# Cross attention: pair sums reduced one slot later, and the steps that follow them moved with it

### What does this kernel compute?

```python
q = (Q @ Wq + bq).reshape(b, q_len, H, HD)          # H = 16 heads of HD = 8
k = (KV @ Wk + bk).reshape(b, kv_len, H, HD)
v = k
scores = jnp.einsum('bqhd,bkhd->bhqk', q, k) / jnp.sqrt(jnp.float32(HD))
attn = jax.nn.softmax(scores, axis=-2)
ctx = jnp.einsum('bhqk,bkhd->bqhd', attn, v).reshape(b, q_len, D)
return ctx @ Wo + bo
...
x = _layernorm(x + _L0_attn_ref(x, ...), axis=-1)
x = _layernorm(x + _L0_xattn_ref(ctx_1024, x, ...), axis=-1)
x = _layernorm(x + _L0_ffn_ref(x, ...), axis=-1)
```

### What was edited?

On DVE the reduction and the inversion of the pair sums go from one slot back to two. The scaling of the values on POOL and the weighted values on PE go from two to three, the output, the residual and the moments from three to four, the normalisation on ACT from seven to eight. Scores, maximum, subtraction, exponential and the addition of the pairs stay where they were. The drain is one slot longer and a new parameter `rush=1` does two of its slots inside the second slot of the next stage, so that the rest of the drain stays in the slots that it had.

```diff
--- before.py
+++ after.py
@@ -122,14 +122,22 @@
 class Part:
 
 
-    def __init__(self, early=None, halves=(), lag=0, parts=2 * G, groups=NG, body=None, prepare=None):
-        self.early, self.halves, self.lag, self.parts = early, halves, lag, parts
+    def __init__(self, early=None, halves=(), lag=0, parts=2 * G, groups=NG, body=None, prepare=None, rush=None):
+        self.early, self.halves, self.lag, self.parts, self.rush = early, halves, lag, parts, rush
         self.groups, self.body, self.prepare = groups, body, prepare or (lambda stage, g: None)
 
     def ahead(self, t):
 
         for n in range(t * self.parts // G, (t + 1) * self.parts // G):
             self.early(0, 0, n)
+
+    def drained(self, n):
+
+        if self.rush is None or n < self.rush:
+            return range(n, min(n + 1, self.lag))
+        if n == self.rush:
+            return range(n, min(n + 2, self.lag))
+        return range(n + 1, min(n + 2, self.lag))
 
     def slot(self, n):
         for half in self.halves:
@@ -155,8 +163,9 @@
                 other.prepare(i + 1, g)
             for t in range(G):
                 n = g * G + t
-                if before and n < before.lag:
-                    before.slot(before.groups * G + n)
+                if before:
+                    for k in before.drained(n):
+                        before.slot(before.groups * G + k)
                 for h, half in enumerate(part.halves):
                     half(g, g % 2, t)
                     if g + 1 < part.groups:
@@ -805,7 +814,7 @@
                     rinv[:, pp, :].unsqueeze(2).to_broadcast([P, H, HD]), ALU.mult).then_inc(c["vz"], 1)
 
             def halve(g, p, t):
-                if n := back(g, p, t, 2):
+                if n := back(g, p, t, 3):
                     scale_values(*n)
                 if n := back(g, p, t, 1):
                     gg, _, tt = n
@@ -816,10 +825,10 @@
                                             ev[:, :, 0, :], ev[:, :, 1, :], ALU.add).then_inc(c["paired"], 1)
 
             def rest(g, p, t):
-                if (n := back(g, p, t, 3)) and n[2] == G - 1:
+                if (n := back(g, p, t, 4)) and n[2] == G - 1:
                     pool_moments(nc, pool, sh, b, c, n[0], n[1])
 
-            return Part(early, (halve, rest), 3)
+            return Part(early, (halve, rest), 4, rush=1)
 
         @stage.on("tensor")
         def _(pe):
@@ -889,14 +898,14 @@
             def first(g, p, t):
                 if n := back(g, p, t, 0):
                     scores(*n)
+                if n := back(g, p, t, 4):
+                    output(*n)
+
+            def second(g, p, t):
                 if n := back(g, p, t, 3):
-                    output(*n)
-
-            def second(g, p, t):
-                if n := back(g, p, t, 2):
                     weigh(*n)
 
-            return Part(early, (first, second), 3)
+            return Part(early, (first, second), 4, rush=1)
 
         @stage.on("scalar")
         def _(act):
@@ -924,7 +933,7 @@
                         .then_inc(c["v"], 1)
 
             def first(g, p, t):
-                if n := back(g, p, t, 3):
+                if n := back(g, p, t, 4):
                     gg, _, tt = n
                     c.await_tile(act, "pv", gg, tt)
                     c.free_last(act, "out_done", gg, tt, 2)
@@ -933,7 +942,7 @@
                         .then_inc(c["oT"], 1)
 
             def second(g, p, t):
-                if n := back(g, p, t, 7):
+                if n := back(g, p, t, 8):
                     scalar_normalise(nc, act, sh, b, c, *n)
                 if n := back(g, p, t, 0):
                     gg, _, tt = n
@@ -944,7 +953,7 @@
                     c.free_last(act, "paired", gg, tt, 4)
                     nc.scalar.activation(pexp[:, tt, :], pe_in[:, tt % 2, :], ACT.Exp).then_inc(c["exp"], 1)
 
-            return Part(early, (first, second), 7)
+            return Part(early, (first, second), 8, rush=1)
 
         @stage.on("vector")
         def _(dve):
@@ -967,15 +976,15 @@
             def slot(g, p, t):
                 if n := back(g, p, t, 0):
                     vector_softmax_in(nc, dve, c, S, mx, pe_in, n[0], n[2])
-                if n := back(g, p, t, 3):
+                if n := back(g, p, t, 4):
                     gg, p2, tt = n
                     if tt == 0:
                         c.await_nth(dve, "xr", gg, 1, 1)
                     vector_residual(nc, dve, sh, b, c, gg, p2, tt, OUT[:, tt * D:(tt + 1) * D])
-                if n := back(g, p, t, 1):
+                if n := back(g, p, t, 2):
                     invert_sums(*n)
 
-            return Part(lambda g, p, part: None, (lambda g, p, t: None, slot), 3, prepare=prepare)
+            return Part(lambda g, p, part: None, (lambda g, p, t: None, slot), 4, prepare=prepare, rush=1)
 
         return stage
```

### Where does the old version spend its time?

One profiled execution on the slowest core, in us unless ns is written; L12 is line 12 of the kernel. 1 busy time (PEld: TensorE's weight loads), 2 busy tenths in 40 slices (PEclk: granted clock), 3 DMA queues, 4 the chain that ended last, 5 costly groups with the idle time before them and its releaser, 6 DMA issues.

```text
span 1647.2 us, 62636 instructions
## 1 busy us (share of the span) xinstructions
PE 1347.4 (82%) x26438; PEld 878.2 (53%) x26438; DVE 1224.6 (74%) x2581; ACT 1013.7 (62%) x1749; POOL 770.0 (47%) x1535
## 2 busy tenths in 40 slices
PE   5788888888867676776677779999999998998897
PEld 2445545555543443444344446666666666666685
DVE  2445655666455887888788869989989999999856
ACT  2465666776644554454566667777777777777645
POOL 2334544455435778777667653433443332332133
PEclk9799999999876888887555569999999999999979
DMA  7000000000000000000000000000000000000012
GB/s 197 2 3 2 3 3 3 3 3 3 2 2 20 16 16 17 20 16 16 1 1 1 1 1 3 3 3 3 3 3 10 16 16 22 16 16 16 3 34 70
DMA packets 28664, 24.22 MB, mean 15 GB/s; under 512 B 3676, under 2 KB 23906, under 8 KB 28386
## 3 DMA queue, kind: packets, MB, share of 16 engines
q1 hardware_dynamic: 28386, 20.21, 4.5%
HBM read 15.94 MB, written 4.19 MB: 12 GB/s over the span
## 4 chain that ended last, share of the span: by engine, by line
PE 36%; issue 22%; ACT 18%; POOL 16%; DVE 7%; SPq 0%; DMA 0%; POOLq 0%; ACTq 0%; DVEq 0%
PE keys_T L577 7%; ACT keys_pexp L662 5%; POOL gla_low L1108 4%; PE keys_E L473 3%; POOL gla_yg L1132 3%; ACT ffn_hqT L1825 3%; DVE cross_mx L338 2%; ACT keys_pT L644 2%; ACT xs L305 2%; PE keys_E L516 2%; PE ffn_OUT L1786 2%; POOL gla_sq L1125 2%; PE cross_O L875 2%; PE keys_O L584 2%; PE keys_S L319 1%
## 5 line engine op out<-in xcount | busy, mean ns | idle before, releaser
L644 ACT ACTIVATE keys_pT<-keys_T 128x512 f32<-128x512 f32 x256 | 152.5, 596 | 107.5 <-PE keys_T L577 104.2
L328 POOL TENSOR_SCALAR keys_spread<-keys_kT,keys_heads 128x512 f32<-128x512 f32 x128 | 86.9, 697 | 259.4 <-ACT keys_kT L608 259.4
L338 DVE TENSOR_REDUCE keys_mx<-keys_S 128x16 f32<-128x1024 f32 x128 | 156.6, 1223 | 38.5 <-PE keys_S L543 23.5
L577 PE MATMUL keys_T<-ident_sb,keys_pexp 128*128 128x128 f32 x1024 | 165.0, 284 | 22.5 <-ACT keys_pexp L662 18.5
L577 PEld LDWEIGHTS keys_T<-ident_sb,keys_pexp 128*128 128x128 f32 x1024 | 112.8, 141 | 97.9 <-ACT keys_pexp L662 50.5
L341 DVE TENSOR_TENSOR keys_pe_in<-keys_S,keys_mx 128x1024 f32<-128x1024 f32 x128 | 156.7, 1224 | 4.4
L1519 DVE COPY_PREDICATED gla_at<-gla_node,gla_GP 128x256 f32<-128x256 int32 x128 | 64.8, 506 | 97.0 <-ACT gla_at L1393 93.6
L662 ACT ACTIVATE keys_pexp<-keys_pe_in 128x1024 f32<-128x1024 f32 x128 | 134.1, 1048 | 0.2 <-DVE keys_pe_in L341 0.2
L697 DVE RECIPROCAL keys_rinv<-keys_O 128x128 f32<-128x128 f32 x128 | 120.4, 941 | 0.0
L945 ACT ACTIVATE cross_pexp<-cross_pe_in 128x1024 f32<-128x1024 f32 x64 | 67.4, 1053 | 69.2 <-DVE cross_pe_in L341 69.0
L1108 POOL TENSOR_TENSOR gla_low<-gla_ex,gla_kT 128x128 f32<-128x128 f32 x160 | 72.0, 482 | 70.8 <-ACT gla_ex L1384 70.8
(11 more groups left out here) (281 smaller groups left out, 3663.6 us busy)
## 6 DMA issues: line engine op xcount, KB each, us to landing
context<-in_ctx_T SPq DMA_DIRECT2D x32, 256.0 KB, 2.7
xs<-in_x SPq DMA_DIRECT2D x8, 512.0 KB, 7.4
out_x<-xs SPq DMA_DIRECT2D x16, 256.0 KB, 2.3
keys_mask_q<-keys_mask_b SPq DMA_DIRECT2D x64, 1.0 KB
keys_bias_right_f<-in_alibi_right SPq DMA_DIRECT2D x1, 512.0 KB, 3.9
ffn_w<-in_L_ffn_w_gate_T SPq DMA_DIRECT2D x1, 256.0 KB, 4.8
ffn_w<-in_L_ffn_w_up_T SPq DMA_DIRECT2D x1, 256.0 KB, 5.0
ffn_w<-in_L_ffn_w_down_T SPq DMA_DIRECT2D x1, 256.0 KB, 5.6
```

The costliest lines, as they stand in the source:

```text
L328: nc.gpsimd.tensor_scalar(spread[:, :, :, j, :].rearrange("q t s k -> q (t s) k"), flat.rearrange("q (a k) -> q a k", k=SEQ), heads[:, j:j ...
L338: nc.vector.tensor_reduce(m, quads(S), X, ALU.max).then_inc(c["mx"], 1)
L577: last = nc.tensor.transpose(T[:, j * P:(j + 1) * P], pexp[:, t % 2, (4 * half + j) * P:(4 * half + j + 1) * P], sh.ident[:, :])
L644: nc.scalar.activation(pT[:, t % 2, 4 * half:4 * half + 4, :].rearrange("q n k -> q (n k)"), T[:, :], ACT.Copy).then_inc(c["pT"], 1)
```

### How fast was the old version?

| what | before |
|---|---|
| time, median of 3 runs | 1647.3 us (1641.71 to 1649.57) |
| the profiled execution | time 1648.98 us, span 1647.2 us |
| busy in the span | PE 1347.4, DVE 1224.6, ACT 1013.7, POOL 770.0 us |
| pair sum, POOL L815, 64 times | 81.6 us, 1275 ns each, 4.6 us idle before it |
| maximum, DVE L338, cross attention, 64 times | 76.0 us, 1187 ns each, 22.2 us idle before it, for PE |
| scaling of the values, POOL L802, 520 to 796 us | 409 ns each |
| bias added to x, POOL L791, once a group, 520 to 796 us | 1274 ns each |
| DVE and POOL busy from 560 to 600 us | 34.95 and 29.93 us of 40 |

### Did it help?

Run time went up by 1.2%.

The changed kernel took 1670.37 us (median of 4 runs, 1659.17 to 1675.24) against 1646.16 us for the kernel before (4 runs, 1641.71 to 1649.57). The ratio is 1.0118, with a 95% interval of 1.0078 to 1.0158: slower by 1.2%. The profiled execution has a span of 1673.5 us.

A forecast was written before the change was run, and what follows sets the result against it. VectorE was taken to set the pace, its pair waits nearly all replaced by waits for scores. About 0.1 us more for each of 16 groups, plus 1 to 2 us, gave 1649 us, range 1639 to 1658.

The forecast's parts named there:

- The pair wait goes, and a wait for the scores takes its place: VectorE, 120 us profiled: the 11.9 us pair wait goes; the score wait, 5.8 us, takes over nearly all of it.
- The start of the moments and of the weighted values: GpSimd: moments start about 3.15 us after the last tile's maximum, behind the bias addition; weighted values 3.73 us later.
- From the query projection to the late maximum, 1.90 us: TensorE to VectorE: 1.90 us, read before the change, put the late maximum 9.9 to 10.0 us in.
- The 9.82 us of before, as the base: In the group shown before the change, the second late maximum started 9.82 us after the maximum at 605.65, instead of 7.4.
- the sum had 0.1: Cross attention stage: about 0.1 us more for each of 16 groups, plus 1 to 2 us.
- The drain keeps its slots: End of the stage: the drain was to stay in the slots it had before.
- The rival, that TensorE catches up and 25 us are gained: Late scores do not bind; 25 us of pair waits gained in full, ending at 1622 us; faster by over 0.5%: 0.16.

### Why was the prediction wrong?

The prediction was 1649 us, no change, in a range of 1639 to 1658; the changed kernel took 1670.37 us, 1.2% slower than before. The mechanism that it named is the one at work; the size of one term of its sum was off, its base was a little too high, and the kernel was slower for it.

The main cause of the added time: from the first to the last maximum of the stage VectorE no longer waits for the pair sums (23.0 us before), but waits 59.7 instead of 13.6 us for the scores. GpSimd's moments (ten small operations for the layer norm) now delay the scaling of the values in the very slot in which the query projection stands between weighted values and scores on TensorE; and TensorE runs the projection and the scores at 1.2 GHz: the projection took 2.07 or 2.08 us in eleven of the twelve ordinary groups, where it had taken 1.17 to 1.70 us (left out are the first two groups, the last, and one with a memset on GpSimd). About half of the added 20.6 us is this order and about half the clock, by the stages of single executions below.

- **The pair wait goes, and a wait for the scores takes its place.** Right in kind, too small in size. VectorE's wait for the scores from 560 to 680 us rose from 5.8 to 26.5 us, where the pair wait of 11.9 us vanished. The prediction had "nearly all of the 11.9" come back; 20.7 us came.
- **The start of the moments and of the weighted values.** Right. The moments were to start 3.15 us after the maximum of the last tile's slot and the weighted values 3.73 us later; they came after 3.03 us and 3.73 us. The weighted values then held TensorE for 0.79 us before the projection, where 1.19 was reckoned.
- **From the query projection to the late maximum, 1.90 us.** This is the term that failed. It took 3.26 us (608.88 to 612.14), of which the projection is 2.07 us where 1.18 was read, and the scores 1.16 us where they had taken 0.69 in that slot. The late maximum came 10.81 us after the other instead of 9.9 to 10.0. In the group of the kernel before from which the 1.90 us was read, the low level was just over when the projection began, at 613.57 us, and the scores behind it ran at full speed. The last number but two of each line is the granted clock:

```profile
610.00:612.00 2.00, 2.00 (x21) 1.24 (x17) 1.78 (x3) 0.18 (x1) 2.00 (x3) 0.50 0.00 0
612.00:614.00 2.00, 2.00 (x68) 1.42 (x67) 1.93 (x5) 1.40 (x3) 0.68 (x1) 0.57 0.03 8
```

With the moments one slot later, the projection falls into the low level whole. The Trainium skill, TensorE: Matmul & The Clock Gate, section "HAM oscillation — how this bites in real kernels", describes matmul bursts that each start at the low clock after a wait for a DMA. This trace agrees in the order of events, with 2.07 us for a product that takes 1.12 at the high clock, but its waits are for other engines and shorter than those of the section's example. In four of the twelve ordinary groups the clock fell behind an idle time of 2.10 us, and in eight it fell earlier, with no idle time above 1.05 us just ahead. So which idle time brings the clock down stays open; the runs show that added work in TensorE's idle time keeps it up.
- **The 9.82 us of before, as the base.** This was read in a group in which the clock was low for longer than in others: half of the twelve ordinary groups of before took only 9.3 us from the maximum of the last tile to the second one after it. Their mean is 9.62 us, and that of the same twelve groups of the changed kernel 10.94 us. With one more projection in TensorE's idle time, whose result nothing reads and which keeps the clock up, the order of before takes 8.85 us (5.12 + 3.73) and the changed order 9.39 us (3.74 + 5.65). With the clock up, the order alone costs 0.54 us a group, where the sum had 0.1.
- **How the 20.6 us of the stage divide.** From the first to the last maximum the stage took 20.6 us more. With TensorE's idle time filled in this way in both orders 10.3 us of it are left (280.2 against 269.9 us): the filler gave 15.9 us in the changed order and 5.6 us in that of before. So about half is the order and half the clock. With the moments cut from ten operations to two (the variance and the power left out), the changed order took 268.9 us against 255.4 us for the order of before, and 249.0 us with half a projection as filler, whose groups then take the same 14.99 us as the groups of the order of before in which VectorE waits for nothing: without the long moments, what the order costs is the clock.
- **The drain keeps its slots.** From the last maximum to the next attention stage it took 200.4 us instead of 196.7. The other kernels of the changed order took 196.2 to 200.2 us there and the other two of the order of before 194.4 and 195.3 us. No run changed the drain alone, so whether these 2 to 4 us belong to it is open.
- **The rival, that TensorE catches up and 25 us are gained.** It did not happen, but it is nearer than it looked: with short moments and the clock up, nearly all of VectorE's slots took the 3.73 to 3.79 us that waiting for nothing gives.

What these runs do not settle: the totals of the filled kernels moved less than their stages. Before with the filler took 0.9998 of before, with a stage 5.6 us shorter in the one execution that was profiled, and the changed kernel with the doubled projection still took 1.0077, with an interval that overlaps that of the changed kernel. By the totals (1.0077 against 0.9998) the order with the clock up is worth about two thirds of the 1.2%, and the share of the clock is not clear of the noise; only with short moments, where the filler took the time from 0.9970 to 0.9852 of before, do the totals show it too. A stage is read from one execution, and runs of one kernel differ by up to 1.4% (1635.78 to 1658.91 us); the halves above are good to a few microseconds.

### What carries over to other kernels?

When a lag is moved to take away one wait, write down for the group's cycle what each engine does in the slot that the late work falls into: here the moments met the one slot in which a projection stands ahead of the scores. A duration of TensorE read from one row holds only at the clock of that row; read the granted clock of the stretch, and price the moved work at both levels, above all where the change makes or moves an idle time of TensorE. A short product that nothing reads, put into that idle time, is a cheap test of whether the clock is the cause.

### What did the runs show of the hardware?

- Half a query projection (0.70 us) without a use, put into a gap of 0.81 us once in a group, shortened the stage from 268.9 to 249.0 us and raised the mean granted clock in it from 0.81 to 0.94.
- The low level does not take a single long idle time of TensorE here: in eight of the twelve ordinary groups of the changed kernel, and in the nine groups with short moments in which VectorE waited for the scores, the clock fell with no idle time above 1.05 us just ahead.
- In two groups of the changed kernel the low level lasted into the next slot (projection 2.08 us, then the key projection 2.07 us and a second wait of 1.06 us), and such a group took 19.88 us where another took 18.35 us. Why it lasted longer there is open.
- The same order of instructions has two lengths of a group depending on where the low level begins. In the kernel before it was 16.8 us in the six groups where the granted clock fell 4.3 to 4.5 us after the start of the last tile's maximum, and 17.4 us in the five where it fell 1.2 to 1.5 us after it.
